# A graph layer and a mixture of experts on one core: the tokens are routed in chunks of 8, 24 and 32 tiles instead of 16, 32 and 16

### What is the reference?

```python
# x: (128, 64, 128) float32, 8192 tokens of 128 channels; adj: (64, 64)
x = x + gnn(layernorm(x), adj, W1, b1, g1, be1, W2, b2, g2, be2)   # 128 -> 256 -> 128, two batch norms
flat = layernorm(x).reshape(-1, 128)
probs = softmax(flat @ router_w.T)                  # 8 experts
topk_probs, topk_idx = top_k(probs, 2)
gates = topk_probs / (sum(topk_probs) + 1e-9)       # spread over the 8 experts
h = silu(flat @ w1[e].T) * (flat @ w3[e].T)         # 341 hidden units in each expert
x = x + sum over e of gates[e] * (h @ w2[e].T)
```

### What was edited?

One constant changes. What follows from it is worked out from the code:

| | before | after |
|---|---|---|
| tiles of the chunks | 16, 32, 16 | 8, 24, 32 |
| slots of the chunks (`SLOTS`) | 40, 72, 40 (152) | 24, 56, 72 (152) |
| dispatch scatters (L351) | 32, 64, 32 | 16, 48, 64 |
| gathers of chunk 0 from `back` (L375) | 32 | 16 |
| home scatters (L360) | 72 + 40 | 56 + 72 |
| groups in the parts that the rows are normalised in (`PARTS`) | 4, 4, 4, 4 | 2, 3, 3, 8 |
| groups whose home rows are loaded after the last slot | 4 | 8 |

```diff
-CHUNKS = (16, 32, 16)
+CHUNKS = (8, 24, 32)
```

### What did one profiled run look like?

How to read it: one execution, slowest core, us unless ns; L and a number is a source line. 1 busy time by engine, 2 the same in 40 slices (tenths; PEclk the granted TensorE clock), 3 DMA queues, 4 the chain that set the end, 5 groups by cost and what they waited for, 6 DMA issues and landing times.

```text
span 572.9 us, 10803 instructions
## 1 busy us (share of the span) xinstructions
PE 462.3 (81%) x2959; PEld 419.0 (73%) x2960; DVE 392.2 (68%) x1236; ACT 323.3 (56%) x821; POOL 351.9 (61%) x358
## 2 busy tenths in 40 slices
PE   2899597597682089999999099999999994999980
PEld 2556242496672089999998099999999994999970
DVE  6997488889787046777776067777777672777763
ACT  2789691774560056666665056666666662666650
POOL 1300032444577777777776777878787877699840
PEclk9999799656555579999999589999999996999995
DMA  7899966212111234344442122333333324551386
GB/s 229 195 153 148 146 112 114 71 43 71 46 52 48 58 91 116 108 117 115 110 112 70 52 72 67 79 74 68 80 70 75 70 59 117 162 169 52 84 237 220
DMA packets 63334, 59.22 MB, mean 103 GB/s; under 512 B 7304, under 2 KB 54455, under 8 KB 63312
## 3 DMA queue, kind: packets, MB, share of 16 engines
q0 software_dynamic: 14768, 27.05, 22.2%
q1 hardware_dynamic: 48544, 31.92, 20.9%
HBM read 27.19 MB, written 32.79 MB: 105 GB/s over the span
## 4 chain that ended last, share of the span: by engine, by line
PE 32%; POOL 28%; issue 20%; DMA 16%; SPq 2%; DVE 1%; ACT 1%; POOLq 0%; ACTq 0%
POOL sent L351 21%; PE ps L993 14%; PE ps L1010 11%; DMA arena<-w_t 9%; PE ps L1001 5%; DMA home<-arena,dest 3%; DMA xs<-x_rows 3%; PE ps L980 2%; POOL home L360 2%; POOL w2s L329 1%; POOL xs L375 1%; DMA big<-home 1%; POOL sent L315 1%; POOL w2s L327 1%; SPq L208 1%
## 5 line engine op out<-in xcount | busy, mean ns | idle before, releaser
L351 POOL DMA_INDIRECT sent<-big,idx x128 | 124.8, 975 | 43.4 <-issue 37.1
L360 POOL DMA_INDIRECT home<-arena,dest x112 | 112.0, 1000 | 41.0 <-issue 25.0
L993 PE MATMUL ps<-w13s,zTh 128*128 x608 | 136.1, 346 | 0.0
L806 DVE TENSOR_TENSOR arena<-ps,arena 128x341 f32<-128x341 f32 x152 | 78.1, 514 | 79.5 <-ACT arena L514 79.5
L1010 PE MATMUL ps<-w2s,hTh 114*128 (+1 forms) x456 | 129.3, 312 | 0.5 <-DVE hTl L810 0.5
L1010 PE MATMUL ps<-w2s,hTl 114*128 (+1 forms) x456 | 116.9, 284 | 0.0
L514 ACT ACTIVATE arena<-ps 128x341 f32<-128x341 f32 x152 | 69.5, 457 | 76.2 <-PE ps L993 74.6
L993 PEld LDWEIGHTS ps<-w13s,zTh 128*128 128x128 f32 x608 | 97.0, 196 | 0.1
L528 ACT ACTIVATE arena<-ps,arena 128x128 f32<-128x128 f32 x152 | 56.2, 370 | 57.4 <-PE ps L1010 34.0
L1010 PEld LDWEIGHTS ps<-w2s,hTl 114*128 114x128 f32 (+1 forms) x456 | 87.9, 193 | 0.0
L1010 PEld LDWEIGHTS ps<-w2s,hTh 114*128 114x128 f32 (+1 forms) x456 | 87.1, 191 | 0.8 <-issue 0.8
(11 more groups left out here) (136 smaller groups left out, 661.2 us busy)
## 6 DMA issues: line engine op xcount, KB each, us to landing
arena<-sent SPq DMA_DIRECT2D x76, 130.0 KB
big<-home SPq DMA_DIRECT2D x11, 512.0 KB, 4.1
sent<-blank POOLq DMA_DIRECT2D x2, 2600.0 KB, 22.2
sent<-blank POOLq DMA_DIRECT2D x1, 4680.0 KB, 51.3
out_rows<-xs SPq DMA_DIRECT2D x11, 256.0 KB, 4.2
arena<-w_t SPq DMA_DIRECT2D x8, 341.0 KB, 3.1
back<-arena SPq DMA_DIRECT2D x20, 128.0 KB
sent<-big,idx POOLq DMA_INDIRECT x128
```

What stands on the lines that cost most here:

```text
L351: gp.indirect_dma_start(sent[c], bass.IndirectOffsetOnAxis(idx[:, k, t:t + 1], 0), zrow[:, t, :], None).then_inc(sent_k1 if k else sent_k0 ...
L360: gp.indirect_dma_start(home[c], bass.IndirectOffsetOnAxis(dest[:, i:i + 1], 0), ysl[:, i, :], None, bounds_check=TOPK * CHUNKS[c] * P - 1 ...
L806: V.tensor_tensor(hsl[:, i % 2, 0:HF], ps13[i % 2][:, HF:2 * HF], sil[:, i % 2, :], ALU.mult).then_inc(h_ok, 1)
L993: ins = mm(o, z[:, b, :], w13_at(e, part, c0, n), start=st, stop=sp_)
```

### How fast was the old version?

| | before |
|---|---|
| median of 3 runs | 580.9 us (579.25 to 582.39) |
| span of the profiled execution | 572.9 us, 10803 instructions |
| mean granted TensorE clock | 0.871 |
| PE busy | 462.3 us (81%) |
| DVE busy | 392.2 us (68%) |
| ACT busy | 323.3 us (56%) |
| POOL busy | 351.9 us (61%) |
| DMA | 59.22 MB, mean 103 GB/s |

### What happened to the run time?

New time over old: 1.0558, so slower.

| | before | after |
|---|---|---|
| median, same chip | 581.0 us (579.25 to 582.39) | 613.24 us (611.63 to 614.48) |
| ratio to the kernel before | 1 | 1.0558 (95% interval 1.0523 to 1.0593) |
| a second set of runs, both on one chip | 573.17 us | 606.90 us, ratio 1.0589 (1.0553 to 1.0626) |

The change costs 5.6 to 5.9%, 32 to 34 us. The profiled execution after has a span of 611.9 us; PE is busy 461.7 us, as before, so TensorE does the same work with more idle time.

The account below looks back on a forecast made before the run. The prediction took the order of work on GpSimd, all 128 dispatch scatters before chunk 1's first home scatter, to bound the kernel. It summed 580.9 + 34 + 2 + 11 - 7 = 621 us, range 608 to 633.

Parts of the forecast that it names:

- The dispatch scatters end at the same moment, and 16 more slots at 2.1 us come behind the gap, 34 us: TensorE's matmuls resume near 330 to 335 us as scatters still end near 324 to 330; 120 slots remain, not 104: +34 us.
- The second gap mostly goes, minus 7 us: TensorE's gap around 475 to 480 us mostly goes, as gathers beside chunk 1 fall from 32 to 16: minus 7 us.
- The tail grows by 11 us: After the last slot, home rows of 8 groups instead of 4 are loaded, added and stored: 9 to 13 us, say 11.
- Larger routing holds GpSimd up by 2 us: Routing a larger last part may hold GpSimd up for 0 to 5 us, counted as 2.
- Scatters starting earlier for the first chunk gain nothing: 16 instead of 32 first scatters end earlier, but the expert stage awaits all three routings; gain goes into some 55 us wait.
- With TensorE idle the scatters might run at 0.97 us: Strongest way to not slower: scatters at 0.97 instead of 1.33 us end some 45 us earlier, 576 us; faster 0.02, same 0.01.
- What bounds is the order of GpSimd's work: GpSimd issues all 128 dispatch scatters, 153.8 to 323.5 us at 1.33 us each, before chunk 1's first home scatter at 324.74.

### Why was the prediction right, and where its sizes and its cause were off?

**The main cause.** GpSimd has to issue all dispatch scatters, the home scatters of the second chunk and whatever gathers lie beside them before the third chunk can run to its end, and the change gives that third chunk 72 slots instead of 40. The code has this twice: the result ring holds eight slots, which home scatters free, and the loads of the third chunk's ninth and later slots wait until all home scatters of the second chunk have landed (line 259). In the changed kernel two limits of about the same length lie on top of each other. One is the ring: no slot past the first chunk and eight more until the last of 128 dispatch scatters is through and a home scatter has landed, so a single wait of 57.4 us stands in its trace and 120 slots instead of 104 come after it. The other is GpSimd's total. From the start of the first dispatch scatter to that of the last home scatter of the second chunk, in us, with what was issued up to there:

| kernel | from | to | scatters and gathers | at 1.32 and 1.9 us |
|---|---|---|---|---|
| before (16, 32, 16) | 151.7 | 475.2: 323.5 | 199 and 31 | 322 |
| changed (8, 24, 32) | 155.0 | 430.6: 275.6 | 183 and 15 | 270 |
| changed, 52 of the third chunk's scatters mixed among the home scatters | 151.4 | 426.3: 274.9 | 183 and 15 | 270 |
| the same, and the 16 gathers moved beside the third chunk | 155.7 | 399.1: 243.4 | 183 and 0 | 242 |
| chunks of 12, 24 and 28 | 149.3 | 434.5: 285.2 | 183 and 23 | 285 |
| chunks of 8, 32 and 24 | 150.8 | 460.5: 309.7 | 199 and 15 | 291 |

In the first five GpSimd is never free for long; its longest wait is one of 5.5 us, ahead of the first home scatter in the third row. In the changed kernel it has a little to spare: from 373 us on it waits some 0.8 us for a result before every fourth of its instructions, and TensorE, behind its long wait, is the later of the two. In the last row it has some 18 us to spare, and the ring alone binds.

With only the long wait taken away by reordering, the kernel took 1.0545 times the kernel before, against 1.0558 and 1.0589 for the change. With the gathers moved as well it took 1.0054 times. That is what shows that both limits have to go. The gathers moved alone were not run; in the changed kernel the first of them starts at 339.8 us, and TensorE is busy in all of 340 to 570 us at a granted clock of 1.00, so there was no wait left for them to give back. Nor was the wait of line 259 tried another way. From the last home scatter of the second chunk to the last matmul it is 79.7 us with 40 slots in the third chunk (475.2 to 554.9), and 149.0 us with 72 slots (430.6 to 579.6).

**The sum, step by step.** Both kernels on one chip had spans of 571.0 and 604.2 us, 33.2 us apart. The prediction had 40 us, for 621 us; measured were 613.24 us, inside its range of 608 to 633 us.

- "The dispatch scatters end at the same moment, and 16 more slots at 2.1 us come behind the gap, 34 us": right. Matmuls resumed at 328.14 and 330.81 us. From there to the last matmul (554.88 and 579.58 us) it took 226.7 and 248.8 us, 22.0 us more. The 256 matmuls of 16 slots, at 154 in 20 us, are 33.2 us; off that go 11.4 us of the second gap, the stop of TensorE around 475 us in the kernel before.
- "The second gap mostly goes, minus 7 us": right in kind, too small. It was worth 11.4 us. TensorE was idle 8.8 us in 440 to 500 us of the kernel before, and the start after the wait ran at a granted clock of 0.88 with 134 matmuls in 20 us instead of 154, which is 2.6 us more. Its reason, that GpSimd keeps up with 16 gathers instead of 32, holds: with 24 gathers a gap of 7 us was back. The prediction read some 7 us off around the empty 5 us window and left out the slow start behind it.
- "The tail grows by 11 us": mis-sized. From the last matmul to the end it is 16.1 us (4 groups) and 24.6 us (8 groups), 8.5 us more. With 6 and 7 groups it was 20.3 and 22.6 us, so a group costs 2.1 us. The prediction took the mean rate of the last 13 us, 242 GB/s, for the groups that are added; the fullest stretch of 10 to 14 us in that tail ran at 311 GB/s with 4 groups and at 314 to 355 GB/s with 7 or 8.
- "Larger routing holds GpSimd up by 2 us": the resume is 2.7 us later, of which 3.3 us are there at the first dispatch scatter, ahead of any routing of the larger chunks. The size fits, the cause given for it doesn't. Turning the order of the blank fills round (the writes of empty rows ahead of the dispatch), so that the weight loads run beside a small one, gained nothing (ratio 1.0611, against 1.0558 and 1.0589 for the change). What the 3.3 us are stays open; the start of one and the same kernel differs by 7.1 us between its two traces (162.1 and 155.0).
- "Scatters starting earlier for the first chunk gain nothing": right. TensorE's first slot started at 194.8 us instead of 199.1, held by VectorE's routing tables where before it was held by the load of its rows, and those 4.3 us went into the 57.4 us wait.
- "With TensorE idle the scatters might run at 0.97 us": they did not; 128 took 169.3 us with 55 us of TensorE idle beside them, as with 16.
- "What bounds is the order of GpSimd's work": half of it. The order makes the long gap, but GpSimd's total beneath it costs about as much. With the order alone changed, the ratio stayed at 1.0545.

**Engine time and landing.** Each dispatch scatter shows 0.97 us on GpSimd, with 0.30 us to the next, and its rows land 2.4 us (median) after its issue. The Trainium skill, "Perfetto Trace Analysis", section "DMA Instruction — SWDGE (GPSIMD)", says that the end shown for such an instruction is when its descriptors are written and not when the data has moved. The trace agrees, by its 0.97 us against 2.4 us. So GpSimd does not wait for the landing, and the 1.32 us per scatter are its own, while the DMA share was 0.12 to 0.17 in the empty windows of the gap.

### What carries over to other kernels?

When a change moves a boundary between stages, count the work of the engine that issues in program order up to that boundary (instructions times their pitch), beside the wait that the chain shows. A long single wait may sit exactly on top of a second limit of the same length, and then reordering only spreads it. A smaller first chunk starts sooner and is paid for with more work behind the last boundary, at TensorE's pace. Here the cure was to mix the scatters and also to move work of the busy engine (16 gathers, 30 us) past the boundary, to a stretch where it is half idle (9 of 20 us busy in 520 to 540 us of the changed kernel).

### What did the runs show of the hardware?

- An indirect scatter of 128 rows of 520 bytes costs GpSimd 0.97 us and a pitch of 1.28 us, 1.32 us with the few copies between; a gather that adds costs 1.59 us and a pitch of 1.9 us. Where GpSimd was the later one, a mixture of both over 243 to 324 us follows this sum to within 2 us, and to within 5 us with one wait of 5.5 us in it.
- Waits of up to 5 us that came again and again went with a lower granted clock. With the scatters mixed it was 0.79 to 0.91 in stretches of 20 us from 300 to 400 us, between the levels of 0.50 and 1.00 that other stretches show, and PE was busy 472.3 us for the same 2959 matmuls, against 458.2 us on the same chip with one long wait in their place. With the gathers moved as well, 14 waits of up to 5.3 us between 300 and 400 us went with 0.91 to 1.00 and 462.1 us.
- The same kernel took 581.0, 569.4 and 573.2 us in three sets of runs, the last two on different chips, 2% apart, with a spread of up to 0.6% in each. A difference of 8 us between traces of different sets need not belong to the change.
